# VectorE's order inside a slot of a selective-scan block: products with C moved next to their scans

**Trace summary.** The page is one execution under the profiler, slowest core; times in us unless marked ns, Lnnn a source line. Parts: engine busy times, 40 slices in busy tenths (PEclk is TensorE's granted clock), DMA queues, the critical chain, the costliest instruction groups (busy, mean ns, idle before and its releaser), DMA issues.

```text
span 2440.9 us, 30553 instructions
## 1 busy us (share of the span) xinstructions
PE 2240.2 (92%) x10140; PEld 1900.0 (78%) x10140; DVE 2229.0 (91%) x2104; ACT 1614.2 (66%) x3763; POOL 2116.4 (87%) x1090
## 2 busy tenths in 40 slices
PE   8989999999899998999989999999989977787879
PEld 7777878888678877888868887788878765666767
DVE  1389999999999999999999999999999999998892
ACT  1467667776777667776677667776677666765550
POOL 0189889999999999999899999999899999999870
PEclk9999999999999999999989998999999998989989
DMA  7454445444454444544455433644345332632342
GB/s 227 143 202 109 139 137 172 150 138 132 125 191 154 147 139 158 165 147 139 136 168 161 148 130 118 208 159 136 117 165 161 122 108 70 202 104 96 112 139 97
DMA packets 133178, 352.15 MB, mean 144 GB/s; under 512 B 38733, under 2 KB 43341, under 8 KB 131549
## 3 DMA queue, kind: packets, MB, share of 16 engines
q1 hardware_dynamic: 110254, 298.28, 37.9%
q10 hardware_dynamic: 22768, 51.93, 6.2%
HBM read 339.14 MB, written 11.02 MB: 143 GB/s over the span
## 4 chain that ended last, share of the span: by engine, by line
PE 42%; POOL 22%; DVE 21%; issue 9%; ACT 6%; DMA 1%; ACTq 0%; SPq 0%; DVEq 0%; POOLq 0%
POOL st L1530 12%; DVE scan L1303 11%; PE late L692 8%; PE ubank L638 7%; PE ubank L611 7%; POOL st L1538 6%; PE gbank L590 3%; DVE st L1315 3%; DVE ubank L1284 2%; PE scan L611 2%; DVE scan L1313 2%; ACT L1223 2%; POOL st L1544 2%; ACT scan L1133 2%; PE gbank L655 2%
## 5 line engine op out<-in xcount | busy, mean ns | idle before, releaser
L1530 POOL TENSOR_TENSOR st<-w_sb,bc 128x1024 f32<-128x1024 f32 x512 | 1198.0, 2357 | 122.7 <-PE gbank L655 110.3
L1303 DVE TENSOR_TENSOR_SCAN scan<-scan,st 128x1024 f32<-128x1024 f32 x512 | 1167.5, 2288 | 33.9 <-ACT scan L1133 18.4
L1133 ACT ACTIVATE scan<-delta,A_sb 128x255 f32<-128x255 f32 x2048 | 846.1, 459 | 0.1
L1538 POOL TENSOR_TENSOR st<-st 128x1024 f32<-128x1024 f32 x255 | 601.1, 2357 | 20.8 <-DVE st L1315 10.8
L611 PE MATMUL ubank<-h,wt 128*128 128x256 f32 x1712 | 423.3, 404 | 93.1 <-ACT qg L1223 87.6
L638 PE MATMUL ubank<-h,wt 128*128 128x256 f32 x2048 | 471.2, 384 | 23.2 <-ACT qg L1223 23.2
L611 PEld LDWEIGHTS ubank<-h,wt 128*128 128x128 f32 x1712 | 345.2, 204 | 161.8 <-ACT qg L1223 109.2
L638 PEld LDWEIGHTS ubank<-h,wt 128*128 128x128 f32 x2048 | 393.6, 193 | 81.7 <-ACT qg L1223 27.2
L1315 DVE TENSOR_TENSOR st<-scan,bc 128x1024 f32<-128x1024 f32 x384 | 453.8, 1208 | 0.0
L692 PE MATMUL late<-yg,wt 128*128 128x256 f32 x1792 | 407.1, 386 | 26.3 <-DVE x L1340 22.1
L1130 ACT ACTIVATE scan<-iota 128x4 f32<-128x4 f32 x512 | 86.9, 170 | 491.7 <-DVE st L1315 455.9
(11 more groups left out here) (219 smaller groups left out, 2257.1 us busy)
## 6 DMA issues: line engine op xcount, KB each, us to landing
wt<-in_W_in SPq DMA_DIRECT2D x256, 512.0 KB, 3.6
wt<-in_W_out SPq DMA_DIRECT2D x132, 512.0 KB, 3.4
wt<-in_cond_W SPq DMA_DIRECT2D x64, 512.0 KB, 3.6
bc<-bc_rows ACTq DMA_DIRECT2D x64, 512.0 KB, 6.8
wt<-G_tiles SPq DMA_DIRECT2D x32, 512.0 KB, 3.6
wt<-in_ffn_B SPq DMA_DIRECT2D x20, 512.0 KB, 3.6
xb<-in_x SPq DMA_DIRECT2D x8, 1024.0 KB, 7.1
x<-in_x ACTq DMA_DIRECT2D x28, 256.0 KB, 4.0
```

The source lines that it names most:

```text
L1133: last = fn(t[:, k, 1:T], delta[:, c, 1:T], ACT.Exp, scale=A_sb[:, col:col + 1])
L1303: v_.tensor_tensor_scan(Tps[q % 2][:, :], Tps[q % 2][:, :], x_, 0.0, ALU.mult, ALU.add).then_inc(scan_done, 1)
L1530: tt(st[:, n % ST_RING, :, :], w_sb[:, i % 2:i % 2 + 1, :].to_broadcast([P, NQ, T]), bc[:, 0, q * NQ:(q + 1) * NQ, :], ALU.mult).then_inc( ...
L1538: tt(st[:, n % ST_RING, :, :], st[:, n % ST_RING, :, :], st[:, (n - 1) % ST_RING, :, :], ALU.add).then_inc(add_done, 1)
```

**Old kernel.**

| | value |
|---|---|
| time, median of 3 runs | 2444.53 us (2444.42 to 2445.68) |
| profiled execution, its time | 2442.7 us |
| profiled execution, its span | 2440.9 us |
| VectorE busy | 2229.0 us, 91% |
| TensorE matmuls busy | 2240.2 us, 92% |
| GpSimd busy | 2116.4 us, 87% |
| ScalarE busy | 1614.2 us, 66% |
| VectorE's 512 scans | 1167.5 us busy, 2288 ns each |
| VectorE's 384 products with C into the ring (q = 0, 2, 3) | 453.8 us busy, 1208 ns each |

**Computes.**

```python
proj = hidden_states @ W_in.T
u, gate = jnp.split(proj, 2, axis=-1)
u = silu(causal_conv_4_taps(u) + conv_b)
dt, Bm, Cm = jnp.split(u @ Wx.T, [R, R + N], axis=-1)      # each RMS-normed
delta = softplus(dt @ Wdt.T + dt_bias)
def step(state, xs):
    d_t, B_t, C_t, u_t = xs
    dA = jnp.exp(d_t[..., None] * A)
    state = dA * state + (d_t * u_t)[..., None] * B_t[:, None, :]
    y_t = jnp.einsum('bdn,bn->bd', state, C_t)
    return (state, y_t)
y = ys + u * D_param
y = y * silu(gate)
return y @ W_out.T
```

**Modification.** Before, VectorE's order was scan 0, scan 1, product 0, product 1, sum of the first pair, scan 2, taps, scan 3, product 2, product 3, y of the chunk before. After, it is scan 0, product 0, scan 1, product 1, sum of the first pair, scan 2, taps, product 2, scan 3, y of the chunk before, product 3. The evacuations keep their places behind scan 0 and scan 1, and the steps of the softmax (one slot in 16) are spread a little differently. No instruction of work is added or dropped.

```diff
                     take_late(i - 1)
                 if weigh:
                     soft_max_step(b - 1, 0)
+                mul(i, 0)
+                if weigh:
+                    soft_max_step(b - 1, 1)
                 scan(i, 1)
                 if i:
                     take_rest(i - 1)
                 if weigh:
-                    soft_max_step(b - 1, 1)
-                mul(i, 0)
-                if weigh:
                     soft_max_step(b - 1, 2)
                 mul(i, 1)
+                add_first(i)
                 if weigh:
                     soft_max_step(b - 1, 3)
-                add_first(i)
+                scan(i, 2)
                 if weigh:
                     soft_max_step(b - 1, 4)
-                scan(i, 2)
-                if weigh:
-                    soft_max_step(b - 1, 5)
                 if i:
                     for v in u_chunks(i - 1):
                         for k in range(TAPS - 1):
                             conv_tap(v, k)
+                if weigh:
+                    soft_max_step(b - 1, 5)
+                mul(i, 2)
                 if c == 13 and b < LAST:
                     norm(b + 1)
                 scan(i, 3)
-                if i == CHUNKS - 1:
-                    y_sum(i - 1)
-                    y_gate(i - 1)
-                mul(i, 2)
                 if b and c == 10:
                     soft_max_in(b - 1)
-                mul(i, 3)
-                if i and i < CHUNKS - 1:
+                if i:
                     if i == NC - 1:
...
                     y_sum(i - 1)
                     y_gate(i - 1)
+                mul(i, 3)
```

**Estimate beforehand.** The prediction took VectorE to bound the kernel where the change acts. From 2444.5 us it added 19 for dependent pairs, took off 3 for GpSimd's waits and added 1 at y: 2461.5 us, predicted as 2461, between 2451 and 2469.

**Outcome.** The edit cost 1.1% of the run time.

The changed kernel takes 2471.86 us, the median of four runs (2467.48 to 2472.85), against 2444.97 us before. The ratio is 1.0108 with a 95% interval of 1.0096 to 1.0120, so it is slower by 27 us. The profiled execution took 2472.85 us, its span is 2471.1 us, 30.2 us more than the 2440.9 us of the kernel before.

What follows compares the result with a forecast made beforehand.

Steps and rivals of the forecast that it cites:

- VectorE bounds, and only its waits and its overlap can change: Where the change acts, VectorE is busy 295.26 of 300 us; reordering its queue wins only idle time and loses by new neighbours.
- The move brings y 1.1 us nearer to TensorE's half-bank job: At y, moved ahead of product 3: VectorE already waits 16.6 us in 15 places there; only 1 us was added.
- A dependent neighbour: On VectorE, a product right behind its own scan costs 0.13 us; some 145 new pairs cost 19 us, all on its path.
- 3 us won from GpSimd's waits: At VectorE's scans, which wait 13.0 us on GpSimd: 3 us of that was counted as won.
- The strongest way to the other side: At the scans: freer ScalarE and GpSimd end both waits, 31.4 us against 19 us of pairs, giving 2432 us; faster 0.07.

**Why the prediction was wrong.**

It had the direction, and missed the size: 2461 us forecast, 2451 to 2469 as the range, 2471.86 us measured. The main cause of the loss is the new place of y (`y_sum`, which waits for TensorE) ahead of product 3. With that move alone, put into the kernel before, it took 2461.5 us against 2444.9 us: 16.6 us, with an interval from 11.5 to 20.0. The remaining part is products next to the scans that they read. With product 0 put back behind scan 1 in the changed kernel it took 2463.0 us against 2471.9 us: 8.9 us. The single runs of these two touch (2459.6 to 2467.7 and 2467.5 to 2472.9 us), so 8.9 is known to a few us only. What is left of the change, product 2 ahead of scan 3 and the softmax steps, is the 1.4 us between 2461.5 and 2463.0 us, less than those runs scatter.

- *VectorE bounds, and only its waits and its overlap can change.* Right. Its busy time rose by 20.0 us with the same instructions, and its waits at y by 16.9 us.
- *The move brings y 1.1 us nearer to TensorE's half-bank job (which writes the other half of y's PSUM bank); that is worth 1 us, because longer slots give TensorE its time back.* This is the step that failed, by 16 us. Slots do give time back, but only what they grow by: in one slot y waited 0.56 us with y moved alone and 0.41 us with the dependent neighbours too. The move itself is 1.13 us per slot. In that slot the way from the last tap over ScalarE's gate and TensorE's matmuls to the end of the half-bank job takes 21.0 us, and in the kernel before TensorE had been done 0.3 us ahead of y there, so no wait showed. The waits of before list only the places that waited already; they don't show the slots that nearly did. By the trace of before, TensorE was done 0.3 to 1.1 us ahead of y in 24 slots, this one among them. After, y waited 32 times and 35.7 us, where it had been 17 times and 18.8 us. About 11 of the 16.9 us more lie in slots where y had not waited, and about 6 us in those where it had, so there too the time wasn't given back.
- *A dependent neighbour (a product right behind the scan that it reads) costs 0.13 us, about 145 of them 19 us.* Price and count are nearly right: a product begins 2.32 us after the start of its own scan and 2.20 us after the start of another's, 0.12 us, and the trace has 150 such pairs. That all of them lie on VectorE's path is what was wrong, and the sum was too high by about 10 us. Putting product 0 back was worth 15.8 us up to slot 112 and 9.4 us at the end of the span. In slots 114 to 118 both kernels go at about 17.37 us a slot, whatever VectorE's order, and in a stretch of 100 us there GpSimd is busy for 98.59 us in both; behind them VectorE waits for TensorE's output parts, 20.3 us before and 12.4 us after, so its longer slots partly fill idle time there.
- *3 us won from GpSimd's waits.* Not a term of its own. The scans' waits on ScalarE and GpSimd together did fall by 8.3 us, from 31.4 to 23.1 us. Most of it lies in the last sequence, where ten waits on GpSimd of 11.1 us in all shrank to six of 5.5 us. But there GpSimd and not VectorE sets the pace, so the added work only fills VectorE's waits there, and this is already in the net figures above.
- *The strongest way to the other side, both scan waits gone altogether at 2432 us.* It didn't come; 23.1 of the 31.4 us stayed.

That the forecast came within 10.4 us of the time is luck in part, as two errors of opposite sign offset each other: 15.6 us too low at y, 10.1 us too high for the neighbours, 3 us of a win that is no separate one, 1.4 us for the rest of the change, and 0.5 us as the kernel before measures 2445.0 us and not 2444.5. That TensorE was late at y for another reason, the softmax steps that now come later, was tried: with these back ahead of the taps TensorE's matmuls waited 3.1 us for the expert weights and not 12.8 us, and the time stayed at 2472.1 us.

The Trainium skill, "VectorE: DVE Perf Modes", section "The DRAIN you can't avoid", tells of eight chained copies that take the same time with a semaphore behind each as with one behind the last. Here the trace differs: the step from a 2.29 us scan to the next instruction is 2.20 us where no result of the scan is waited for and 2.32 us where it is. The measurement decides for this kernel: 0.12 us per wait on the neighbour's result.

**What to carry to other kernels.**

Before an instruction that waits for another engine is moved up, look in the trace at how far ahead that engine finished in every kind of slot, and not only at the waits that exist: a wait of zero may be a margin of 0.3 us, and a wait that exists can grow by the whole move, as one did from 0.27 to 1.40 us with y moved alone. Keep independent work between a long VectorE instruction and the one that reads its result, and when an experiment puts an instruction elsewhere, check which neighbours it pulls together. A per-slot cost is only to be multiplied by the slots in which that engine sets the pace.

**What the runs showed of the hardware.**

The matmuls behind an idle spell of TensorE vary in length between repeats of the same slot. Once in each sequence of 16 slots, around its end, TensorE waits 3.7 us for the gate. The 16 matmuls that follow took 6.4 us in five of five such slots of the changed kernel, but in the kernel with y moved alone:

```profile
1282.94 6.45 PE L611 MATMUL ubank<-h,wt 128*128 128x256 f32 x16 [3.70 <-ACT qg L1223]
...
1568.75 5.22 PE L611 MATMUL ubank<-h,wt 128*128 128x256 f32 x16 [3.70 <-ACT qg L1223]
```

These are two places in its timeline of TensorE, with the same wait ahead. The windows of the changed kernel (stretch, us, PE, PEld, DVE, ACT, POOL, clock, DMA) show the granted clock in such a spell and right behind it:

```profile
1579.50:1585.70 6.20, 6.20 (x16) 5.04 (x17) 6.17 (x7) 5.94 (x14) 6.12 (x4) 0.56 0.01 5
1585.80:1592.00 6.20, 6.20 (x31) 5.45 (x30) 6.17 (x6) 3.99 (x11) 6.12 (x4) 1.00 0.63 205
```

At 0.56 most of the spell was at the lower level, 1.2 GHz, and behind it the clock was at 2.4 GHz; the next 16 matmuls, at the upper level, took 3.6 us. The difference of 1.2 us goes straight on to y in the next slot: in the kernel with y moved alone it waited 1.44 us after the long case and 0.20 us after the short one. In the kernel before, y waited 0.2 us at most after the long case and not at all after the short one, so its place behind product 3 hid nearly all of it. With y moved alone, and with product 0 put back in the changed kernel, three of five spells were long; in the changed kernel all five were, which is 2.4 us more at y than with product 0 put back. This fits the scatter of single runs of the kernel with y moved alone, 2457 to 2465 us, but no run varied the spell by itself, so that link is not shown. The Trainium skill, "TensorE: Matmul & The Clock Gate", Part 1, says that the number of slow matmuls at the start varies from run to run of one kernel. The trace agrees in kind, and shows it between repeats inside one run.
